# Vision layer on one core: initial loads split by use, and group 0 projected ahead of the embedding of group 1

## The edit

The initial loads count on semaphores by their use: identity, table with the q/k biases, w_qk, w_v, the four rows (bv, bo, gamma, beta), masks, and a rest. Positions and first row are issued behind the first of three pieces of the embedding weights, and the second group's patches behind w_v. The embedding of group 1 moves from step 0 to step 1, behind the projections of group 0, and writes to bank 7; it no longer waits for the hidden rows of group 0. The six filler products of step 1 go. VectorE makes the biases and the first slots in step 0 instead of step 1. The patches of group 2 are loaded once group 0 is embedded. Each engine's waits follow.

```diff
--- before.py
+++ after.py
@@ -211,8 +211,10 @@
 
         EMBED_PIECES = 3
         w_embed_loaded = [sem(f"w_embed_loaded_{i}") for i in range(EMBED_PIECES)]
-        embed_loaded, qk_loaded, attn_loaded, ffn_loaded = (
-            sem("embed_loaded"), sem("qk_loaded"), sem("attn_loaded"), sem("ffn_loaded"))
+        embed_loaded, ident_loaded, table_loaded, w_qk_loaded, w_v_loaded, rows4_loaded, masks_loaded = (
+            sem("embed_loaded"), sem("ident_loaded"), sem("table_loaded"), sem("w_qk_loaded"), sem("w_v_loaded"),
+            sem("rows4_loaded"), sem("masks_loaded"))
+        attn_loaded, ffn_loaded = sem("attn_loaded"), sem("ffn_loaded")
         second_patches_loaded = sem("second_patches_loaded")
         patches_loaded, embedded, hidden_made = sem("patches_loaded"), sem("embedded"), sem("hidden_made")
         dve_ready = sem("dve_ready")
@@ -260,7 +262,7 @@
         b1_dram = nc.dram_tensor("b1_dram", (EXPERTS, HIDDEN), f32).ap()
         b2_table = b2.rearrange("p (e n) -> (p e) n", n=EMBED)
 
-        EMBED_LOADS, QK_LOADS, ATTN_LOADS = 3, 4, 6
+        EMBED_LOADS, TABLE_LOADS, ATTN_LOADS = 2, 2, 4
         WEIGHT_LOADS = 16
         ROUTE_STEPS = 6
         SOURCE_READY, TABLE_READY = 15, 19
@@ -271,6 +273,9 @@
         def hidden_of(g):
             return hidden[0:T, ds(g % IN_FLIGHT * EMBED, EMBED)]
 
+        def p_h_of(g):
+            return bank[7][0:T, 0:EMBED] if g == 1 else p_h
+
         def head_of(n):
 
             r, j = n // 4, n % 4
@@ -333,24 +338,31 @@
         @block.sync
         def _(sp):
             sp.dma_start(patch_sb, patches[0, :, :]).then_inc(patches_loaded, 16)
-            for i in range(EMBED_PIECES):
+            def load_piece(i):
+
                 piece = slice(i * KP * EMBED // EMBED_PIECES, (i + 1) * KP * EMBED // EMBED_PIECES)
                 sp.dma_start(w_embed_sb[:, piece], w_embed[:, piece]).then_inc(w_embed_loaded[i], 16)
+
+            load_piece(0)
             sp.dma_start(position_sb[0:T, :], position).then_inc(embed_loaded, 16)
             sp.dma_start(first_row_sb[0:T, :], first_row).then_inc(embed_loaded, 16)
-            sp.dma_start(ident[:, :], identity).then_inc(embed_loaded, 16)
+            for i in range(1, EMBED_PIECES):
+                load_piece(i)
+            sp.dma_start(ident[:, :], identity).then_inc(ident_loaded, 16)
+            for dst, src in ((b_qk_sb, b_qk), (tab, table)):
+                sp.dma_start(dst[:, :], src).then_inc(table_loaded, 16)
+            sp.dma_start(w_qk_sb, w_qk).then_inc(w_qk_loaded, 16)
+            sp.dma_start(w_v_sb, w_v).then_inc(w_v_loaded, 16)
             sp.dma_start(second_patches, patches[1, :, :]).then_inc(second_patches_loaded, 16)
-            for dst, src in ((w_qk_sb, w_qk), (b_qk_sb, b_qk), (tab, table)):
-                sp.dma_start(dst[:, :], src).then_inc(qk_loaded, 16)
-            sp.dma_start(big[0:T, 0:masks_sb.shape[1]], masks).then_inc(qk_loaded, 16)
-            for dst, src in ((w_v_sb, w_v), (rows4_sb, rows4), (w_o_sb, w_o), (w_switch_sb, w_switch),
-                             (b_switch_sb, b_switch), (b1_sb, b1)):
+            sp.dma_start(big[0:T, 0:masks_sb.shape[1]], masks).then_inc(masks_loaded, 16)
+            sp.dma_start(rows4_sb, rows4).then_inc(rows4_loaded, 16)
+            for dst, src in ((w_o_sb, w_o), (w_switch_sb, w_switch), (b_switch_sb, b_switch), (b1_sb, b1)):
                 sp.dma_start(dst[:, :], src).then_inc(attn_loaded, 16)
 
             sp.dma_start(ids_dram, no_ids).then_inc(ids_cleared, 16)
 
             def load_patches(g):
-                sp.wait_ge(embedded, g)
+                sp.wait_ge(embedded, g if g > 2 else 1)
                 sp.dma_start(patch_sb, patches[ds(g, 1), :, :].rearrange("a p n -> (a p) n")) \
                     .then_inc(patches_loaded, 16)
 
@@ -470,8 +482,8 @@
             def step(t, place):
                 inverse_deviations(t)
                 if t == 1:
-                    pool.wait_ge(qk_loaded, 16 * QK_LOADS)
-                    pool.wait_ge(attn_loaded, 16 * ATTN_LOADS)
+                    pool.wait_ge(table_loaded, 16 * TABLE_LOADS)
+                    pool.wait_ge(rows4_loaded, 16)
                 if t == 4:
                     pool.wait_ge(ids_cleared, 16)
                     pool.wait_ge(constants_made, 6)
@@ -651,8 +663,8 @@
 
             def step(t, place):
                 if isinstance(t, int) and t == 1:
-                    act.wait_ge(qk_loaded, 16 * QK_LOADS)
-                    act.wait_ge(dve_ready, 8)
+                    act.wait_ge(table_loaded, 16 * TABLE_LOADS)
+                    act.wait_ge(dve_ready, 7)
                 if runs(t, 2):
                     copy_probsT(t - 2)
                 if runs(t, 1):
@@ -752,7 +764,7 @@
 
             def embed(g):
 
-                second = isinstance(g, int) and g == 1
+                second = g == 1
                 if second:
                     pe.wait_ge(second_patches_loaded, 16)
                 else:
@@ -760,12 +772,11 @@
                 pixels = second_patches if second else patch_sb
                 if later(g, 2):
                     pe.wait_ge(v_copied, g - 1)
-                if later(g):
                     pe.wait_ge(hidden_made, g)
                 for k in range(KP):
                     if isinstance(g, int) and g == 0 and k % (KP // EMBED_PIECES) == 0:
                         pe.wait_ge(w_embed_loaded[k // (KP // EMBED_PIECES)], 16)
-                    ins = mm(p_h, pixels[:, k * T:(k + 1) * T], w_embed_sb[:, k * EMBED:(k + 1) * EMBED],
+                    ins = mm(p_h_of(g), pixels[:, k * T:(k + 1) * T], w_embed_sb[:, k * EMBED:(k + 1) * EMBED],
                              start=(k == 0), stop=(k == KP - 1))
                 ins.then_inc(embedded, 1)
 
@@ -793,7 +804,7 @@
 
             def project_v(g):
 
-                pe.wait_ge(hidden_made, up_to(g + 2))
+                pe.wait_ge(hidden_made, up_to(g + 2) if g else 1)
                 if later(g):
                     pe.wait_ge(v_copied, g)
                 for k in range(KE):
@@ -888,10 +899,9 @@
                 if runs(t, 5):
                     count(t - 5)
                 if isinstance(t, int) and t == 0:
-                    embed(1)
-                    pe.wait_ge(embed_loaded, 16 * EMBED_LOADS)
-                if isinstance(t, int) and t == 1:
-                    pe.wait_ge(qk_loaded, 16 * QK_LOADS)
+                    pe.wait_ge(ident_loaded, 16)
+                if t == 1:
+                    pe.wait_ge(w_qk_loaded, 16)
 
 
                 if runs(t, 1):
@@ -899,8 +909,7 @@
                 if runs(t, 2):
                     turn_probs(t - 2)
                 if isinstance(t, int) and t == 1:
-                    pe.wait_ge(attn_loaded, 16 * ATTN_LOADS)
-                    pe.wait_ge(dve_ready, 8)
+                    pe.wait_ge(w_v_loaded, 16)
                 if runs(t, 1):
                     project_v(t - 1)
                 if runs(t, 2):
@@ -909,8 +918,9 @@
                     turn_inverse(t - 2)
                 early = isinstance(t, int) and t == 1
                 if early:
-                    keep_clock(WAIT_PRODUCTS)
-                if runs(t, 0) and not early:
+                    embed(t)
+                    pe.wait_ge(dve_ready, 8)
+                elif runs(t, 0):
                     turn_normed(t)
                 if runs(t, 4):
                     turn_normed2(t - 4, place, t - 4)
@@ -918,6 +928,7 @@
                     score(t - 1)
                 if early:
                     turn_normed(t)
+                    pe.wait_ge(attn_loaded, 16 * ATTN_LOADS)
                     turn(p_b1, b1_sb[:, :], ident[:, :]).then_inc(b1_turn, 1)
                 if runs(t, 4):
                     route(t - 4)
@@ -1061,7 +1072,7 @@
                 dve.wait_ge(embedded, g + 1)
                 if later(g, IN_FLIGHT):
                     dve.wait_ge(payload_copied, 2 * (g - IN_FLIGHT) + 2)
-                v.tensor_tensor(hidden_of(g), p_h, position_sb[0:T, :], ALU.add) \
+                v.tensor_tensor(hidden_of(g), p_h_of(g), position_sb[0:T, :], ALU.add) \
                     .then_inc(hidden_made, 1)
 
             def inverse_deviations(t):
@@ -1214,22 +1225,24 @@
                     invert(t - 2)
                 if runs(t, 5):
                     top_prob(t - 5, 1 - place)
-                if isinstance(t, int) and t == 1:
-                    dve.wait_ge(qk_loaded, 16 * QK_LOADS)
+                if t == 1:
+                    dve.wait_ge(masks_loaded, 16)
+                    v.tensor_copy(masks_sb[0:T, :], big[0:T, 0:masks_sb.shape[1]]).then_inc(dve_ready, 1)
+                inverse_deviations(t)
+                if runs(t, 0):
+                    normalize(t)
+                if t == 0:
+                    dve.wait_ge(table_loaded, 16 * TABLE_LOADS)
                     v.tensor_copy(next_slot[:, :], col("first_slot")).then_inc(dve_ready, 1)
```

(8 more changed lines are left out.)

## What the kernel has to compute

```python
tokens = einsum('bnd,ed->bne', patches, W) + b
h = concatenate([cls, tokens], axis=1) + pos_embedding
x = layernorm(h)
q, k, v = heads(x @ Wq + bq), heads(x @ Wk + bk), heads(x @ Wv + bv)     # 16 heads of 16
att = softmax(where(causal, q @ k.T / 4, -inf))
y = (att @ v) @ Wo + bo
h = h + layernorm(y) * gamma + beta
t = layernorm(h)
prob = softmax(t @ switch_w + switch_b); route = argmax(prob)
h = h + max(prob) * (gelu(t @ w1[route] + b1[route]) @ w2[route] + b2[route])
```

## The kernel as it stood

| what | before |
|---|---|
| time, median of 3 runs (lowest to highest) | 297.79 us (295.58 to 299.5) |
| profiled execution, its own time / its span | 296.66 us / 294.6 us |
| TensorE products busy | 248.4 us (84%) |
| VectorE busy | 179.1 us (61%) |
| ScalarE busy | 175.6 us (60%) |
| share of TensorE in the chain that ended last | 63% |
| embedding of group 0: first product starts, length | 5.04 us, 3.29 us |
| turn of group 0 (L779), copy of it (L629) | 0.35 us, 0.36 us |
| first scores (L810) start | 24.09 us |
| embedding of a group in a later step | 2.75 us |

### Its profile

One profiled execution on the slowest core, in us unless ns is written; L12 is line 12 of the kernel. 1 busy time (PEld: TensorE's weight loads), 2 busy tenths in 40 slices (PEclk: granted clock), 3 DMA queues, 4 the chain that ended last, 5 costly groups with the idle time before them and its releaser, 6 DMA issues.

```text
span 294.6 us, 7562 instructions
## 1 busy us (share of the span) xinstructions
PE 248.4 (84%) x2505; PEld 170.0 (58%) x2505; DVE 179.1 (61%) x510; ACT 175.6 (60%) x597; POOL 105.4 (36%) x133
## 2 busy tenths in 40 slices
PE   8469899999999999996957228077999999999992
PEld 7358686877878878785745118023455544444451
DVE  1134366676877778776465581504677788777751
ACT  1025976977979779797682030244766676676540
POOL 0120202305134052251413630456465666664212
PEclk9889999999999999999885555669999999999998
DMA  7863956656325194100101122577887887878500
GB/s 209 260 251 141 369 193 251 255 225 216 132 95 200 42 390 150 30 24 9 34 1 34 32 41 24 164 217 257 271 257 235 275 249 228 272 238 283 158 20 36
DMA packets 17713, 49.87 MB, mean 169 GB/s; under 512 B 2986, under 2 KB 3528, under 8 KB 15628
## 3 DMA queue, kind: packets, MB, share of 16 engines
q1 hardware_dynamic: 13452, 37.82, 37.3%
q0 software_dynamic: 4224, 11.58, 12.9%
HBM read 45.38 MB, written 4.03 MB: 168 GB/s over the span
## 4 chain that ended last, share of the span: by engine, by line
PE 63%; ACT 12%; DMA 10%; issue 5%; DVE 4%; SPq 3%; POOL 2%; DVEq 0%; POOLq 0%; ACTq 0%
PE bank L983 13%; PE bank L1002 12%; ACT arena L618 7%; PE bank L768 5%; PE bank L789 5%; PE bank L824 4%; DMA b_sb<-in_b_dram 4%; PE bank L1014 4%; PE bank L814 4%; PE bank L810 4%; DMA ids_dram<-token_ids,slot 3%; PE bank L848 3%; PE bank L856 3%; PE bank L800 2%; ACT arena L605 2%
## 5 line engine op out<-in xcount | busy, mean ns | idle before, releaser
L618 ACT ACTIVATE arena<-bank,top 111x111 f32<-111x111 f32 x176 | 59.1, 389 | 21.5 <-DVE top L1102 21.5
L433 POOL TENSOR_SCALAR var_eps<-moments 111x3 f32<-111x3 f32 x15 | 4.0, 264 | 110.7 <-DVE moments L1057 110.6
L983 PE MATMUL bank<-expert_weights,arena 128*32 x88 | 41.6, 615 | 1.6 <-ACT arena L710 1.1
L618 ACT ACTIVATION_READ_ACCUMULATOR arena<-bank,top 111x1 f32 x176 | 42.7, 243 | 0.0
L1002 PE MATMUL bank<-arena 128*32 128x256 f32 x528 | 42.2, 381 | 0.0
L1002 PE MATMUL bank<-expert_weights,arena 128*32 x176 | 41.7, 380 | 0.1
L983 PE MATMUL bank<-arena 128*32 128x512 f32 x264 | 41.8, 615 | 0.0
L695 ACT ACTIVATE arena<-expert_weights 128x1024 f32 x22 | 23.2, 1057 | 22.6 <-PE bank L983 12.2
L1102 DVE TENSOR_REDUCE top<-bank 111x4 f32<-111x444 f32 x44 | 24.2, 612 | 10.7 <-PE bank L814 10.7
L1002 PEld LDWEIGHTS bank<-expert_weights,arena 128*32 128x32 f32 x176 | 18.4, 110 | 19.5 <-issue 8.3
L702 ACT ACTIVATE arena<-expert_weights 128x1024 f32 x22 | 23.1, 1055 | 9.7 <-PE bank L1002 9.7
(11 more groups left out here) (126 smaller groups left out, 534.3 us busy)
## 6 DMA issues: line engine op xcount, KB each, us to landing
expert_weights<-in_experts_dram SPq DMA_DIRECT2D x16, 1024.0 KB
arena<-in_experts_dram SPq DMA_DIRECT2D x22, 512.0 KB
arena<-in_patches_dram SPq DMA_DIRECT2D x10, 333.0 KB, 2.9
rows_dram<-arena SPq DMA_DIRECT2D x11, 222.9 KB
arena<-in_w_embed_dram SPq DMA_DIRECT2D x3, 256.0 KB, 4.4
arena<-in_w_qk_dram SPq DMA_DIRECT2D x1, 512.0 KB
arena<-in_rows_dram SPq DMA_DIRECT2D x1, 512.0 KB, 4.4
arena<-in_masks_dram SPq DMA_DIRECT2D x1, 344.3 KB
```

The lines of the kernel that those rows point to most:

```text
L618: ins = nc.scalar.activation(probs[0:T, n * T:(n + 1) * T], scores[r][0:T, j * T:(j + 1) * T], ACT.Exp, bias=top[0:T, n:n + 1], accum_out= ...
L983: ins = mm(p_hidden[half][rows_of(strip), :], xT[:, k * P + strip * STRIP:k * P + (strip + 1) * STRIP], w1, start=(k == 0), stop=(k == KE ...
```

## Expected

Before the steady token steps, first loads and the serial preparation of groups 0 and 1 were taken to bound the kernel. The terms, -0.2 us at the softmax and +1.0 us for slow projections, gave 298.6 us; range 294.8 to 301.4 us.

## On the chip

The kernel now needs 1.6% more time.

The changed kernel takes 302.54 us (median of 4 runs, 300.76 to 302.99) against 298.47 us for the kernel before beside it (median of 4): a ratio of 1.0159, 95% interval 1.0103 to 1.0214. It is slower by about 1.6%. The ratio is estimated from fast runs taken beside each other, so it need not equal the quotient of two medians (here 4.07 us, or 1.4%).

The account below looks back on a forecast made before the run.

Parts of the forecast that it names:

- the positions and first row cost 3 us of queue: Initial loads: positions and first row, now ahead of two thirds of the embedding weights, delay those weights by 3 us.
- embedding 0 ends near 11.7 us: First group's embedding on TensorE: ends near 11.7 us rather than 8.3.
- The sum: Whole kernel: -0.2 us for the first softmax's start plus 1.0 us for slow projections, giving 298.6 us.
- 3.4 us from there to the normalized rows: Group 0 after its embedding: 3.4 us to the normalized rows, as before (11.84 to 15.23).
- projections of 2.04 and 1.12 us and embedding 1 of 2.75 us: TensorE from 16.1 us: projections 2.04 + 1.12 us, then embedding 1 2.75 us at full clock, ending at 22.0 us.
- the term for the clock: Projections behind the 3.5 us gap ahead of the first turn: part probably runs slowly, about 1 us more.
- 4.5 us from the end of embedding 1 to the softmax: Group 1 behind embedding 1: normalizing, turning and copying take 4.5 us, so the softmax starts at 26.5 us.
- everything behind the first softmax moves one for one: Rest of the kernel: moves one for one with the first softmax, which started at 26.69 us before.
- at full clock the new order gains nothing: Start of the kernel: first softmax at 26.5 us against 26.69 before, so nothing is gained.
- The slower alternative: Low clock lasts through embedding 1 (4.50 for 2.75 us, projections 1.6 times as long): 3.7 us together, 301.5 us.
- The faster one: Initial loads: positions cost the weights under 1 us, softmax comes 2 to 3 us earlier, 295.3 us.
- the strongest rival: Theory B of the experiments: only the serial place of embedding 1, behind group 0's projections, costs; no chance given.

## Review

### Why the prediction was wrong

The main cause of the slowdown: TensorE stands idle for 3.0 us in front of the last two thirds of embedding 0 (that of group 0) and for 3.6 us behind it, and what follows each gap runs near half clock (0.57 and 0.52 granted). With filler products in both gaps and nothing else changed, the kernel took 298.98 us, a ratio of 1.0012 to the kernel before, where the change had 302.54 us and 1.0159; the first softmax started at 26.23 us instead of 31.05, and before the change at 26.64.

Point by point, with what was predicted first:

- Predicted: the positions and first row cost 3 us of queue, which falls on the weights, and embedding 0 ends near 11.7 us. This was right for the wait: the weights were there at 9.95 us, where before the last product of the embedding had been issued by 7.9 us, and at full clock (1.98 us) the embedding would have ended at 11.93. But eight of the twelve recorded products waited for them, and at 634 ns a product instead of 379 ns they took 3.38 us: the embedding ended at 13.33 us. The sum gave this stretch no clock loss although it put an idle wait in front of it. Group 0's rows were so made at 13.44 us, 1.56 us later than before (11.88), where they had waited for the positions; 1.40 of these are the clock.
- Predicted: 3.4 us from there to the normalized rows. Measured 3.36 us (13.44 to 16.80).
- Predicted: projections of 2.04 and 1.12 us and embedding 1 of 2.75 us, the low clock worth 1 us in all. This is the step that failed: the term for the clock was mis-sized. The projections took 3.73 and 1.91 us and embedding 1 3.21 us. Taken between the trace with filled gaps and that without, the low clock cost 1.40 us in embedding 0 and about 3.0 us behind it, 4.4 us for the 1.0 that the sum had. The prediction had read the trace before rightly (at 12.45 us, behind an idle gap of 4.12 us, products ran at a granted clock of 0.63) and then charged it to part of the projections only, instead of to every product up to the point where the clock returns.
- Predicted: 4.5 us from the end of embedding 1 to the softmax. Measured 4.73 us (26.32 to 31.05).
- Predicted: everything behind the first softmax moves one for one. Right: 4.4 us at the first softmax, 4.8 us in the span, 4.1 us between the medians.
- Predicted: at full clock the new order gains nothing, softmax at 26.5 us. The run with filled gaps had 26.23 us, with the weights 0.44 us earlier. This held.
- The slower alternative, low clock through embedding 1 for 3.7 us in all and 301.5 us, named what happened, left out embedding 0 (1.4 us) and took the rest at 3.7 us instead of 3.0; the stated range ended at 301.4 us, just under it. The kernel before, at 298.47 us beside the changed one, also stood 0.7 us above the 297.79 from which the sum started. The faster one, that the positions cost the weights under 1 us, did not occur: they cost over 2 us.

How the 4.41 us at the first softmax come about can be read from three runs in a row. With embedding 1 put back into step 0 and the rest of the change kept, it started at 24.67 us, 1.97 us before that of the kernel before, since neither the load of b1, which landed at 21.75 us, nor the six fillers stand in front of the scores any more; that kernel is faster than the one before (296.92 us, ratio 0.9935, 0.9893 to 0.9976). Embedding 1 behind the projections, at full clock, costs 1.56 us (26.23). The low clock (with 0.44 us of later weights) costs 4.82 us (31.05). The 1.56 us are a difference between two traces that wait for different things, masks in one and the normalizing of group 1 in the other, and no run isolates them. So the strongest rival, that the serial place of embedding 1 costs by itself, is right in kind and about a third of the size of the clock. The place of the positions is part of the same cause: with them back behind the weights the first gap went, the kernel took 301.05 us (ratio 1.0062), and the projections behind the one gap that was left, 6.51 us long, still took 3.72 us. So there are two cures for the same gap: the second embedding back in it, or products on zeros.

On the clock, the traces show 0.57 and 0.52 granted behind the two gaps, and 1.00 from 16.9 to 23.1 us once they were filled. The Trainium skill, "TensorE: Matmul & The Clock Gate", Part 1: The HAM clock gate, says of the mechanism that the low level is the default and activity releases it. The traces agree: products on zeros sufficed to bring 0.52 to 1.00.

Why two small loads delay the weights by 2 us: they bring 111 KB each in 111 rows. While the masks, 344 KB in 111 rows, were still outstanding in the kernel before, at 13.4 to 16.9 us, the DMA engines were busy 0.23 of the time and moved 83 GB/s, against 0.98 and 291 GB/s from 5.0 to 8.4 us; 0.23 of 16 is 3.7 engines, with a few small loads outstanding beside the masks. So such a transfer seems to keep a few engines long, and what is issued behind it would wait for its share on those. In the changed kernel the bytes alone don't explain the wait: by 8.4 us the DMA engines had moved 1.59 MB (133 GB/s to 5.0 us, 272 from there), more than the 1.35 MB of patches, weights, positions and first row, and the weights were complete only at 9.95 us. With the two loads back behind the weights the embedding ran through without a wait, so the place of these loads is the cause of the delay; that it works through few engines is argued, not shown. The Trainium skill, "DMA: Bandwidth & Descriptors", Why a DMA increments its semaphore by 16 and not by 1, states that a transfer uses the largest number of engines up to 16 that divides the outer dimension on both sides; for 111 rows that gives 3, an estimate by that page. No run here counted the engines of one transfer; the 3.7 above are near it.

What stays open: the scores start behind the same idle time of 1.88 us in several of these kernels, and ran at full clock in some and partly at the low one in others (with the second gap alone filled, 1.84 us for 1.02; with only the positions put back, 1.31). The projection of the last group took 2.0 to 2.7 us in most traces and 3.59 us in two, those of the kernels with the positions back behind the weights. With the positions and embedding 1 both put back the kernel was not measurably different from the kernel before (1.003, 0.9986 to 1.0074) although its softmax started 0.95 us earlier, and it was slower than with embedding 1 alone put back (0.9935, 0.9893 to 0.9976). One profile each doesn't tell chance from kernel there.

### What to carry to other kernels

When a reordering puts a wait of several microseconds in front of TensorE, don't price only the wait: price everything behind it at the low clock until the trace shows it back, here 4.4 us for two gaps of 3.0 and 3.6 us. Independent work that stood in such a gap, as the second embedding did, was also what kept the engine busy; if it has to move, put something else there, even products on zeros. And before a small load is put ahead of a large one, look at how long its kind stays on the queue: the two loads here bring 0.2 MB, an estimated 0.8 us at the 291 GB/s measured before, and they cost over 2 us.

### What was not expected of the hardware

The granted clock of the profile and the lengths of the products disagree in the first microseconds. From 0 to 5 us the stretch says 1.00 in both kernels, but the start's filler products take 421 ns at the median and the 16 of them 3.78 us, while 22 of the same shape took 2.62 us from 6.53 us on when the gaps were filled. Product lengths of one shape are the surer sign there.

The masks landed at 21.44 us in the run with embedding 1 put back and at 21.66 us in the run with both put back; in the kernel before, where they were issued ahead of w_v, work that waited for them began at 18.55 us. The split of the semaphores freed the scores from b1 (21.75 us), and they started at 22.07 and 22.29 us instead of 24.09. Their other condition, ScalarE's copies of q and k, was met at 21.28 and 20.88 us, so the later place of the masks in the queue took back 0.8 and 1.4 us of that.

In the changed kernel the 1.88 us of idle time between embedding 1 and the scores is no load either. The scores wait for VectorE to convert the masks, and that instruction (27.60 us) stands in VectorE's list behind the rows and statistics of group 1, which wait for embedding 1. No run moved it, and it need not bring the softmax forward: VectorE was at the normalized rows and the values until 30.48 us.
